# Linear recurrence with decay: bonus term split off, values by value index, 32-wide PE tiles, group norm by matrices

## The diff under test

The host stores values, gates, output rows and group-norm parameters by value index first and head second. The bonus term `(sum_i r_i u_i k_i) * v_j` is computed apart, from one product `r*k` per pair (GpSimd), a matrix `bonus_w` (TensorE) and a product with v (VectorE), so the scan's output is only multiplied by r, on VectorE. Spreading uses stationary slices of 32 rows, two sequences at a time; head sums use 32 stationary columns and write 32 partitions each, feature-major. Group norm works feature-major with the matrices `centre_w` and `mean_w` on TensorE, and with square, logarithm and exponential on ScalarE. Copies of k and v and first columns go to ScalarE, the last addition to GpSimd and in place into x. The queues are written out for all slots, in a new order. GpSimd makes the new matrices at the start of the stage.

```diff
...
+        pick = sb("pick", [P, JJ, P])
+        head_sum = sb("head_sum", [P, JJ, JJ, HT])
+        bonus_w = sb("bonus_w", [P, KC, P])
+        mean_w = sb("mean_w", [P, P])
+        centre_w = sb("centre_w", [P, P])
+        gn_half = sb("gn_half", [P, 2 * KC])
...
-        VB = core.banks[:, 0:2, :].rearrange("p n c -> p (n c)").rearrange("p (j t) -> p j t", j=J)
-        OG = bank[2]
-        MIX = [bank[i] for i in (4, 5, 3, 4, 5)]
-
...
+        VB = core.banks[:, 0:NT, :].rearrange("p a (j b t) -> p a j b t", j=JJ, b=PAIR)
+        OG = bank[4]
+        X, Y, Z = bank[5], bank[6], bank[7]
+        MIX = [X, Y, Z, X, Y]
...
+        def slots(slot):
+            for p in range(-1, NP + 1):
+                slot(p)
...
-            def times_r(p, par, s):
-
-                k, b = s // PAIR, s % PAIR
-                gp.wait_ge(read["r"], p + 1)
-                gp.wait_ge(q_ok, p * UNITS + (s + 1))
-                gp.tensor_tensor(prod[:, s % 2, :, :], prod[:, s % 2, :, :],
-                                 rT[:, par, k, b * P:(b + 1) * P][:, None, :].to_broadcast([P, J, P]), ALU.mult).then_inc(prod_ok, 1)
...
+            def multiply_rk(a):
+                gp.wait_ge(read["r"], a + 1)
+                gp.wait_ge(read["k"], a + 1)
+                wait(gp, ready["c"], a)
+                gp.tensor_tensor(rk[:, :, :], rT[:, parity(a), :, :], kT[:, parity(a), :, :], ALU.mult).then_inc(rk_ok, 1)
...
+            def times_gate(c):
+                gp.wait_ge(affine_ok, c + 1)
                 gp.wait_ge(read["g"], c + 1)
-                gp.tensor_tensor(per_token, per_token, gate[:, par, :, :], ALU.mult).then_inc(z_ok, 1)
-
...
+                wait(gp, ready["out"], c)
+                gp.tensor_tensor(zT[:, :, :], affine[:, :, :], gate[:, parity(c), :, :], ALU.mult).then_inc(z_ok, 1)
+
+            def finish(c):
+                gp.wait_ge(read["ff"], c + 1)
+                gp.tensor_tensor(core.x[:, pair_of(c), :], gated[:, :, :], core.x[:, pair_of(c), :], ALU.add).then_inc(result_ok, 1)
...
-            def spread_v(p, par, s):
-
-                k, b = s // PAIR, s % PAIR
+            def spread_v(p, k):
+
                 pe.wait_ge(read["v"], p + 1)
-                if not (static(p) and p == 0 and s == 0):
-                    pe.wait_ge(kv_ok, p * (2 * UNITS) + (2 * s - 1))
-                for j in range(J):
-                    mm = pe.matmul(VB[:, j, :], pick[:, j, :], vT[:, par, k, b * P:(b + 1) * P], start=True, stop=True)
-                mm.then_inc(vb_ready, 1)
+                wait(pe, kv_ok, p * UNITS + k * PAIR)
+                for j in range(JJ):
+                    for a in range(NT):
+                        rows = slice(a * ROWS_OF, (a + 1) * ROWS_OF)
+                        mm = pe.matmul(bank[a][:, j * PT:(j + 1) * PT], pick[rows, j, :], vT[rows, parity(p), k, :], start=True, stop=True)
+                mm.then_inc(v_spread, 1)
 
             def sum_heads(p, s):
 
-                pe.wait_ge(prod_ok, p * UNITS + (s + 1))
+                n = p * UNITS + s
+                pe.wait_ge(prod_ok, n + 1)
                 if s == 0:
-                    wait(pe, og_read, p)
-                b, k = s % PAIR, s // PAIR
-                for j in range(J):
-                    at = (b * KC + k) * P + j * HT
-                    mm = pe.matmul(OG[:, at:at + HT], prod[:, s % 2, j, :], head_sum[:, :], start=True, stop=True)
-                mm.then_inc(sum_ready, 1)
+                    wait(pe, unit_ok, p)
+                for j in range(JJ):
+                    for a in range(NT):
+                        mm = pe.matmul(OG[a * ROWS_OF:(a + 1) * ROWS_OF, s * P:(s + 1) * P], head_sum[:, j, :, :].rearrange("p e h -> p (e h)"),
+                                       prod[:, n % 2, a * JJ + j, :], start=(j == 0), stop=(j == JJ - 1))
+                mm.then_inc(summed, 1)
...
+            def bonus_sums(a):
+                pe.wait_ge(rk_ok, a + 1)
+                pe.wait_ge(read["rate"], a + 1)
+                wait(pe, read["rr"], a - 1)
+                for k in range(KC):
+                    mm = pe.matmul(X[:, k * PT:(k + 1) * PT], bonus_w[:, k, :], rk[:, k, :], start=True, stop=True)
+                mm.then_inc(ready["c"], 1)
+
+            def centre(p):
+                pe.wait_ge(raw_ok, p + 1)
+                pe.wait_ge(read["c"], p + 1)
+                pe.matmul(OG[:, :], centre_w[:, :], raw[:, :], start=True, stop=False)
+                pe.matmul(OG[:, :], centre_w[:, :], bonus[:, parity(p), :, :].rearrange("p k t -> p (k t)"), start=False, stop=True).then_inc(centred, 1)
+
+            def variance(p):
+                pe.wait_ge(square_ok, p + 1)
+                wait(pe, read["g"], min(p + 2, NP))
+                wait(pe, read["xc"], p)
+                pe.matmul(Y[:, :], mean_w[:, :], square[:, :], start=True, stop=True).then_inc(ready["var"], 1)
...
+            def copy_raw(p):
+                act.wait_ge(summed, p * UNITS + UNITS)
+                wait(act, centred, p)
+                act.activation(raw[:, :], OG[:, :], ACT.Copy).then_inc(raw_ok, 1)
+
+            def square_centred(p):
+                act.wait_ge(centred, p + 1)
+                wait(act, ready["var"], p)
+                act.activation(square[:, :], OG[:, :], ACT.Square).then_inc(square_ok, 1)
+
+            def group_rstd(p):
+                act.wait_ge(ready["var"], p + 1)
+                act.activation(log_var[:, :], Y[:, :], ACT.Ln, bias=core.eps[:, 0:1]).then_inc(read["var"], 1)
+                act.wait_ge(read["var"], p + 1)
+                wait(act, unit_ok, p)
+                act.activation(grstd[:, :], log_var[:, :], ACT.Exp, scale=-0.5).then_inc(grstd_ok, 1)
+
+            def scale_rows(c):
+                act.wait_ge(unit_ok, c + 1)
+                wait(act, z_ok, c)
+                for k in range(KC):
+                    done = act.activation(affine[:, k, :], unit_var[:, k, :], ACT.Identity, scale=gn_half[:, k:k + 1], bias=gn_half[:, KC + k:KC + k + 1])
+                done.then_inc(affine_ok, 1)
...
-
-            def scan(p, par, s):
-                k, b = s // PAIR, s % PAIR
+                dve.scalar_tensor_tensor(gate[:, parity(a), :, :], g_tanh[:, :, :], 1.0, halves(Y), ALU.add, ALU.mult).then_inc(read["g"], 1)
+
+            def make_bonus(a):
+                dve.wait_ge(ready["c"], a + 1)
+                dve.wait_ge(read["v"], a + 1)
+                dve.tensor_tensor(bonus[:, parity(a), :, :], halves(X), vT[:, parity(a), :, :], ALU.mult).then_inc(read["c"], 1)
+
+            def scan(p, s):
+                k, b = of_unit(s)
                 n = p * UNITS + s
-                wait(dve, q_ok, n)
-                dve.wait_ge(vb_ready, n + 1)
-                dve.tensor_tensor(kv[:, :, 1:P + 1], VB, kT[:, par, k, b * P:(b + 1) * P][:, None, :].to_broadcast([P, J, P]), ALU.mult).then_inc(kv_ok, 1)
-                dve.tensor_scalar(kv[:, :, 0:1], state0[:, k, bass.ds(p * PAIR + b, 1), :].rearrange("p b j -> p j b"), 1.0, None, ALU.mult).then_inc(kv_ok, 1)
-                dve.wait_ge(kv_ok, n * 2 + 2)
+                dve.wait_ge(read["k"], p + 1)
+                dve.wait_ge(v_spread, p * KC + k + 1)
+                wait(dve, scan_ok, n - 1)
+                dve.tensor_tensor(kv[:, n % 2, :, 1:P + 1].rearrange("p (a j) t -> p a j t", j=JJ), VB[:, :, :, b, :],
+                                  kT[:, parity(p), k, tokens(b)][:, None, None, :].to_broadcast([P, NT, JJ, P]), ALU.mult).then_inc(kv_ok, 1)
+                dve.wait_ge(kv_ok, n + 1)
                 dve.wait_ge(decay_ok, n + 1)
-                dve.tensor_tensor_scan(states[:, :, :].rearrange("p j t -> p (j t)"), decay[:, s % 2, :, :].rearrange("p j t -> p (j t)"),
-                                       kv[:, :, :].rearrange("p j t -> p (j t)"), 0.0, ALU.mult, ALU.add).then_inc(scan_ok, 1)
+                wait(dve, prod_ok, n)
+                dve.tensor_tensor_scan(states[:, :, :].rearrange("p j t -> p (j t)"), decay[:, n % 2, :, :].rearrange("p j t -> p (j t)"),
+                                       kv[:, n % 2, :, :].rearrange("p j t -> p (j t)"), 0.0, ALU.mult, ALU.add).then_inc(scan_ok, 1)
                 dve.wait_ge(scan_ok, n + 1)
-                if not (static(p) and p == 0 and s < 2):
-                    dve.wait_ge(sum_ready, p * UNITS + (s - 1))
-
-                dve.scalar_tensor_tensor(prod[:, s % 2, :, :], kv[:, :, 1:P + 1], core.col(pre + "u", k), states[:, :, 0:P],
-                                         ALU.mult, ALU.add).then_inc(q_ok, 1)
-
...
+                dve.wait_ge(read["r"], p + 1)
+                wait(dve, summed, n - 1)
+                dve.tensor_tensor(prod[:, n % 2, :, :], states[:, :, 0:P],
+                                  rT[:, parity(p), k, tokens(b)][:, None, :].to_broadcast([P, J, P]), ALU.mult).then_inc(prod_ok, 1)
+
+            def unit_variance(c):
+                dve.wait_ge(grstd_ok, c + 1)
+                wait(dve, affine_ok, c)
```

(172 more changed lines are left out.)

385 lines of the change are left out of this document (175 added, 210 removed).

## The computation

```python
def _block(x, state, ...):
    xa = _ln(x, ln1_w, ln1_b)
    sx = jnp.concatenate([state[:, 1:2] - xa[:, :1], xa[:, :-1] - xa[:, 1:]], axis=1)
    xxx = jnp.tanh((xa + sx * maa_x) @ maa_w1).reshape(b, l, 5, DM)
    xxx = jnp.einsum('blfd,fde->blfe', xxx, maa_w2)
    xm = xa[:, :, None] + sx[:, :, None] * (maa_stack + xxx)
    xk, xw, xv, xr, xg = (xm[:, :, j] for j in range(5))
    w = jnp.exp(-jnp.exp(time_decay + jnp.tanh(xw @ td_w1) @ td_w2)).reshape(b, l, h, s_)
    r = (xr @ Wr.T).reshape(b, l, h, s_)
    k = (xk @ Wk.T).reshape(b, l, h, s_)
    v = (xv @ Wv.T).reshape(b, l, h, s_)
    g = jax.nn.silu(xg @ Wg.T)
    def step(s, rkvw):
        r_t, k_t, v_t, w_t = rkvw
        a = k_t[..., :, None] * v_t[..., None, :]
        out = jnp.einsum('bhi,bhij->bhj', r_t, u * a + s)
        s = a + w_t[..., :, None] * s
        return (s, out)
    _, out = jax.lax.scan(step, s0, rkvw)
    # group norm of each head (8 values), then gn_w, gn_b
    x1 = x + og * g @ Wo.T
    xc = _ln(x1, ln2_w, ln2_b)
    # token shift of xc to xk2 and xr2
    rr = jax.nn.sigmoid(xr2 @ Wfr.T)
    kk = jnp.square(jax.nn.relu(xk2 @ Wfk.T))
    return x1 + rr * (kk @ Wfv.T)
```

## Baseline

| what | before |
|---|---|
| median of 3 runs | 2364.75 us (2362.14 to 2367.24) |
| the profiled execution, its span | 2361.19 us, 2359.5 us |
| first instruction of the recurrence | 1882.96 us |
| TensorE busy in 2060 to 2300 us | 206.6 of 240 us |
| VectorE busy in 2060 to 2300 us | 189.4 of 240 us |
| ScalarE, GpSimd busy in 2060 to 2300 us | 76.7, 83.4 of 240 us |
| granted TensorE clock in its six 40 us stretches | 0.85, 0.79, 0.74, 0.90, 0.80, 0.79 |

### One profiled run, no edit

The page is one execution under the profiler, slowest core; times in us unless marked ns, Lnnn a source line. Parts: engine busy times, 40 slices in busy tenths (PEclk is TensorE's granted clock), DMA queues, the critical chain, the costliest instruction groups (busy, mean ns, idle before and its releaser), DMA issues. The chain is left out here.

```text
span 2359.5 us, 40465 instructions
## 1 busy us (share of the span) xinstructions
PE 2116.9 (90%) x15416; PEld 1857.7 (79%) x15416; DVE 1376.1 (58%) x2740; ACT 955.2 (40%) x2642; POOL 558.5 (24%) x358
## 2 busy tenths in 40 slices
PE   6987886989999999997999999999798788888886
PEld 4665665978999999986899999998797656667775
DVE  6886884345455456454555454654234767877885
ACT  4774776544333333323332333333353222333332
POOL 3553553532000000002200000000352233333331
PEclk9998997999999999998999999999899877878887
DMA  4001003000000000031000000001000000000000
GB/s 153 2 2 37 15 6 134 11 7 6 6 0 4 4 4 4 4 101 50 5 6 0 4 4 4 4 25 58 25 1 19 22 1 1 5 5 4 4 10 9
DMA packets 34357, 45.37 MB, mean 19 GB/s; under 512 B 2145, under 2 KB 26305, under 8 KB 33985
## 3 DMA queue, kind: packets, MB, share of 16 engines
q1 hardware_dynamic: 34240, 43.78, 5.5%
HBM read 33.28 MB, written 2.10 MB: 15 GB/s over the span
## 5 line engine op out<-in xcount | busy, mean ns | idle before, releaser
L693 ACT ACTIVATE arena<-banks 128x512 f32<-128x512 f32 x128 | 72.9, 596 | 417.0 <-PE banks L574 414.2
L686 ACT ACTIVATE arena<-banks,arena 128x129 f32<-128x129 f32 x512 | 180.7, 375 | 135.3 <-DVE arena L737 135.3
L501 POOL TENSOR_TENSOR w_hT_lo<-arena,w_hT_hi 128x512 fp32r<-128x512 f32 x16 | 21.2, 1324 | 901.8 <-ACT w_hT_hi L661 901.8
L362 DVE TENSOR_TENSOR x_new<-x,banks 128x512 f32<-128x512 f32 x32 | 22.0, 688 | 364.6 <-PE banks L606 234.6
L606 PE MATMUL banks<-arena 128*128 128x256 f32 x1024 | 229.6, 382 | 0.0
L606 PEld LDWEIGHTS banks<-arena 128*128 128x128 f32 x1024 | 191.9, 190 | 35.4 <-issue 10.6
L756 DVE COPY arena<-banks 128x512 f32<-128x512 f32 x128 | 88.6, 692 | 210.3 <-PE banks L584 210.3
L928 POOL TENSOR_TENSOR arena<-arena 128x1024 f32<-128x1024 f32 x64 | 150.2, 2371 | 136.8 <-DVE arena L1187 136.8
L1121 ACT ACTIVATE arena<-arena 128x128 f32<-128x128 f32 x512 | 162.5, 394 | 3.5 <-DVE arena L1196 3.3
L116 PE MATMUL banks<-w_hT_lo,w_hi 128*128 128x256 f32 x512 | 151.8, 296 | 6.8 <-POOL w_hT_lo L501 6.8
L116 PE MATMUL banks<-w_kv_lo,w_hi 128*128 128x256 f32 x512 | 145.2, 284 | 3.8 <-DVE arena L723 3.8
(11 more groups left out here) (275 smaller groups left out, 5759.3 us busy)
## 6 DMA issues: line engine op xcount, KB each, us to landing
arena<-ctx_t SPq DMA_DIRECT2D x32, 256.0 KB, 2.5
arena<-in_L_xattn_wq SPq DMA_DIRECT2D x8, 512.0 KB, 4.2
arena<-in_L_xattn_wk SPq DMA_DIRECT2D x8, 512.0 KB, 5.6
arena<-in_L_xattn_wv SPq DMA_DIRECT2D x8, 512.0 KB, 6.8
arena<-in_L_xattn_wo SPq DMA_DIRECT2D x2, 2048.0 KB, 13.0
x<-in_x SPq DMA_DIRECT2D x4, 512.0 KB, 5.5
arena<-in_L_xattn_w SPq DMA_DIRECT2D x2, 1024.0 KB, 11.2
ctx_t<-in_ctx_t SPq DMA_DIRECT2D x1, 2048.0 KB, 12.5
```

Of the source, the lines that this page charges most:

```text
L686: done = act.activation(prob[:, b, i, :], score_tile(c, j), ACT.Exp, scale=SCALE, bias=shift[:, b, i:i + 1], accum_out=total[:, b, i:i + 1])
```

## Forecast, written ahead of the run

TensorE's in-order queue was taken to set the slot: 51.5 us falling to 45, 6.5 us times 8 is 52 us, plus some 6 us from a shorter tail, giving 2306 us, range 2265 to 2345 us.

## Timing with the edit

The kernel now needs 3.6% less time.

The changed kernel takes 2279.66 us (2277.46 to 2281.4, four runs), against 2364.55 us in the same measurement: ratio 0.964, 95% interval 0.9624 to 0.9657. It is 84.9 us faster. The profiled span went from 2359.5 to 2276.8 us.

A forecast was written before the change was run, and what follows sets the result against it.

The forecast's parts named there:

- TensorE's in-order queue sets the slot: Slot of four scans: TensorE, busy 44 us of a slot against VectorE's 41, sets its length, with waits on GpSimd's product by r.
- I expect no gain from the sums, from half of today's cost to the same: Head sums on TensorE, 10.3 us a slot: at 490 ns an instruction, between half that cost and the same.
- The saving in TensorE's busy time: All TensorE work of a slot taken together: 2 to 7 us less.
- The spreads: Spreads of v on TensorE, 8.6 us a slot: two of 16 instructions with 32 rows take about 3 us, 5.5 less.
- the new products for bonus, centring and variance: Work added on TensorE by the change: about 4 us a slot.
- A slot is 51.5 us: Length of a slot of four scans before the change, from 31 steps of 12.9 us each.
- The forecast of 45 us for the new one: Length of a slot after the change: 45 us, 6.5 us less, counted eight times as 52 us.
- a shorter tail: Stretch after the last scan: some 6 us less.
- VectorE gets about 8 us less and is not the limit: VectorE loses group-norm passes, copies and an addition, gains two products: about 8 us less a slot, so not the limit.
- The 4 us of waits on GpSimd in the sums go: TensorE's waits on GpSimd in the head sums, 4 us, disappear.
- The feared other side: 32-column sums run singly at 490 ns, 31 us a slot instead of 10: slot near 56 us, about 2400 us; slower 0.08.

## Review

### Why the time fell by more than forecast

**The main cause is that TensorE's head sums and spreads of v now run four at a time.** With only these two put back on the whole array, the kernel took 2332.3 us instead of 2279.7: 52.6 of the 84.9 us, or two thirds by the ratios to the kernel before measured beside each. The sixteen instructions of a sum take 0.64 us where they take 1.95 on the whole array, the sixteen of a spread 1.15 us instead of 3.62. The Trainium skill, page "TensorE: Matmul & The Clock Gate", section "Measured speedup vs the span model", gives a speedup of 3.07 for four row tiles and 2.38 for three column tiles, both with 512 moving columns. The trace has 3.1 for four row tiles (256 moving columns, float32), which agrees, and 3.0 for four column tiles (128 moving columns), one tile more than in the page's figure.

**"TensorE's in-order queue sets the slot": right as far as it was tried.** Eight more passes on VectorE behind the last scan, 5.8 us a slot and 46 us in all, made the kernel only 1.8 us slower, while putting back the spreads alone made it 35.0 us slower. But TensorE is not busy throughout: of a slot of 42.5 us it is idle for 6.3, and half of that is one wait of 3.20 us ahead of the first sum.

**"I expect no gain from the sums, from half of today's cost to the same": wrong, and the term of TensorE's sum that was mis-sized most.** Their cost was taken from an instruction with 64 columns of weights (490 ns), which runs alone; four groups of 32 columns side by side were allowed for only down to half. They went from 10.3 to 3.0 us of a slot. The saving in TensorE's busy time was 10.3 us a slot (46.5 to 36.2) against 2 to 7 forecast. The spreads were sized well: 8.6 to 2.3 us, with about 3 expected. So were the new products for bonus, centring and variance: in one slot they kept TensorE busy for 4.0 us, with about 4 expected.

**But the sums' 7.3 us are not all gain.** With the sums alone put back the kernel took 2291.3 us, 11.7 us more, where its own longer time adds up to 42 us. Of these 5.2 us a slot, 2.6 are given back by the clock and 0.8 by a wait that the longer sum covers. Each slot has a gap of 3.20 us ahead of its first sum, and behind it the granted clock is 0.50, that is 1.2 GHz. A long sum spends that slow time itself; a short one leaves it to the products behind it: eight of them took 3.92 us behind a sum of 1.08 us, and 2.36 us behind one of 3.35 us. The mean granted clock in the full slots was 0.86 with tiles, 0.92 with the sums back and 0.95 with sums and spreads back. The same skill page, section "What's actually happening", tells of a clock that is lowered when the engine idles and raised again by work; the rows agree: slow behind the gap, fast later in the same run of products. Later in the slot eight products run at 1.2 GHz again (3.78 us), with only two short waits of 0.85 and 0.48 us ahead of them, and they do so with the long sums too.

**"A slot is 51.5 us": wrong.** This was the mean over 31 steps from first to last scan, and the first slot (46.7 us) and the stretch after the last slot's first scan (23 us for three steps) are shorter. A full slot was 54.9 us. The forecast of 45 us for the new one was 2.5 us too high; the difference of 6.5 us was in fact 12.5 us in each of six full slots and 14.2 in the first, less 3.0 in the last stretch. Of the 6.0 us a slot that the forecast missed, 3.4 are the base and 2.5 the new slot.

**That the total came within 26 us is in part luck.** The forecast counted 6.5 us for each of eight slots, 52 us, and 6 us for a shorter tail. The slots saved 37 us more than that, and the two ends together gave 12 us less than forecast (the last stretch, the tail and the first scan). The two errors partly cancel.

**"VectorE gets about 8 us less and is not the limit": right,** 43.5 to 35.3 us a slot. Its relief was bought with matrices and ScalarE passes (16.9 to 22.1 us a slot), and as far as it was tried it is worth little time: the work put back behind the last scan was hidden. Work put back at other places of the slot was not tried.

**"The 4 us of waits on GpSimd in the sums go": they went, but others came in their place.** Ahead of the sums TensorE had waited 28.0 us in seven slots for GpSimd, 4.0 a slot; in the changed kernel it waits 26.9 us there, 3.8 a slot, for VectorE. Most of that is for the new group norm: the next pair's first sum may not write before VectorE's normalising product has read the bank, and this product comes behind a matrix product, two table loads, a logarithm and an exponential. TensorE's idle time in a slot fell by 2.1 us only, from 8.4 to 6.3. Busy and idle time together fell by 12.4 us a slot, where the forecast's two terms, 2 to 7 and 4, add up to 6 to 11. Behind the new wait the granted clock is 0.50.

The product by r over GpSimd did cost time. With the bonus put back into the scan's output and the product by r on GpSimd, the changed kernel took 2293.0 us, 13.3 more; on top of full-array sums and spreads it cost 18.2 us (2332.3 to 2350.5). In the kernel before, the product by r moved to VectorE gave 12.7 us, but with its ten executions in two groups, about 23 us and about 3 us faster, so this figure is not settled.

**The tail: 3.1 us instead of 6.** And the forecast left out that the first scan comes later, by 6.4 us, 1.5 of them a later start of the stage: VectorE's new order puts the first gate and bonus ahead of it, and it sat idle 13.0 us until ScalarE had done the gate's tanh at 1917.5 us.

**The feared other side did not come.** Sums one by one at 490 ns would have made the kernel slower; at 40 ns apiece (0.64 us for sixteen) they are far from it. The price of 56 us a slot for this case was also too low by the forecast's own terms: 44 us of TensorE, 21 more for the sums and 4 for the new products, less 5.5 for the spreads, is over 60. Written-out queues gave nothing (ratio 1.0005, 0.9992 to 1.0018, when only they were changed).

**About 8 us stay unassigned** (4 to 12 by the interval). With sums, spreads and bonus all undone the kernel was still faster than before, ratio 0.9967 (0.9951 to 0.9984). Group norm by matrices, copies on ScalarE and the order of work share that; which of them it is was not tried. A rival to all three as a saving of work is the clock. The kernel before has two gaps of over 3.6 us in a slot, one for GpSimd's product and one for VectorE's work ahead of the low-rank projections, and a granted clock of 0.80 in its full slots; the kernel with all three undone has 0.91, and 3.3 us less of TensorE's busy time in a slot. An estimate from the rows of one slot each, taking every slow row against the same products at 2.4 GHz: the low clock costs 8.4 us in the kernel before, 3.4 us in the one with all three undone and 5.4 us in the changed one. So the clock could account for the whole of those 3.3 us. No run shows it by itself.

### What to carry to other kernels

Products whose weights are of use in 32 rows or 32 columns only should be laid out so that four of them sit side by side in the array: here that made them three times as fast. It took a reordering of the weights on the host and smaller 0/1 matrices. Do not size such a tile by the time of one instruction; look for how long a run of them takes. And do not count busy time taken off TensorE in full where it lies right behind a gap: the time at the low clock moves on to the next products.

Before crediting work taken off an engine, put it back as idle passes: here 46 us of VectorE's work, at one place of the slot, cost 1.8 us. And when a wait is taken away, ask which wait ends last at that spot afterwards: here one of 4.0 us a slot was followed by one of 3.8.

### What was not expected of the hardware

- Four column groups overlap as well as four row groups: 16 instructions of 128 columns in 0.64 us against 1.95 on the whole array. Four instructions with 64 weight columns, two calls one behind the other, still took 1.97 us.
- With the longer sums and spreads TensorE's granted clock was 0.95 in the full slots instead of 0.86. They cost 52.6 us together where their own longer times add up to 81 us ((1.95 - 0.64) x 32 + (3.62 - 1.15) x 16). A slot would need 10.2 us more by these times; TensorE's busy time rose by 6.4 and the slot by 5.7.
- A square root was replaced by logarithm and exponential, and each of the two loads a table of its own here, 1.28 us each, so no load was saved: 32 in 1950 to 2280 us after, 31 in 1950 to 2360 us before. Timeline after, in the tail:

```profile
2244.17 1.28 ACT L2142 ACT_TABLE_LOAD   x1
...
2245.47 0.69 ACT L2142 ACTIVATE arena<-banks,eps 128x512 f32<-128x512 f32 x1
2246.17 1.28 ACT L2145 ACT_TABLE_LOAD   x1
2247.47 0.63 ACT L2145 ACTIVATE arena<-arena 128x512 f32<-128x512 f32 x1
```
